# Edge-count slots of four nodes split into two halves of 64 slots and two nodes

**Profile.** The page is one execution under the profiler, slowest core; times in us unless marked ns, Lnnn a source line. Parts: engine busy times, 40 slices in busy tenths (PEclk is TensorE's granted clock), DMA queues, the critical chain, the costliest instruction groups (busy, mean ns, idle before and its releaser), DMA issues.

```text
span 2220.3 us, 27393 instructions
## 1 busy us (share of the span) xinstructions
PE 1414.5 (64%) x9615; PEld 1115.4 (50%) x9615; DVE 1047.1 (47%) x2057; ACT 795.9 (36%) x1230; POOL 1003.0 (45%) x1044
## 2 busy tenths in 40 slices
PE   0246566566666557657656556856776768778877
PEld 0135455455555446546544334645555646566655
DVE  6634545545455545445444544523333335345555
ACT  3122333322333323333334443423333334344444
POOL 4753433444434443444444546054554522555552
PEclk9977887778778778778787767978887878888898
DMA  7435433433333333333333437434444445445553
GB/s 231 99 90 142 123 87 93 131 94 97 111 100 101 101 96 109 110 98 96 98 85 109 136 116 216 130 100 122 131 131 110 135 120 160 113 139 150 137 165 96
DMA packets 320638, 266.99 MB, mean 120 GB/s; under 512 B 32329, under 2 KB 298084, under 8 KB 320500
## 3 DMA queue, kind: packets, MB, share of 16 engines
q1 hardware_dynamic: 272836, 189.44, 29.0%
q0 software_dynamic: 33552, 69.34, 12.4%
q10 hardware_dynamic: 14112, 6.43, 1.0%
HBM read 212.08 MB, written 53.00 MB: 119 GB/s over the span
## 4 chain that ended last, share of the span: by engine, by line
PE 42%; another core or an unknown queue 24%; issue 14%; DVE 13%; ACT 5%; DMA 1%; ACTq 0%; DVEq 0%; SPq 0%
PE pc L1461 14%; PE ps L1305 7%; PE pc L1265 4%; PE ps L904 4%; PE ps L995 3%; DVE Jt L1239 2%; ACT Cb L1277 2%; DVE Kt L1394 2%; DVE Rt L1225 2%; PE ps L1535 2%; PE pc L1261 1%; PE pc L1263 1%; PE ps L1176 1%; DVE RW L1236 1%
## 5 line engine op out<-in xcount | busy, mean ns | idle before, releaser
L879 POOL DMA_INDIRECT Dt<-h_d,idx x624 | 607.2, 973 | 737.3 <-PE ps L904 545.1
L1500 POOL DMA_INDIRECT Dg<-g_d,idx x390 | 370.8, 951 | 429.0 <-PE ps L1535 216.9
L1461 PE MATMUL pc<-Kt,hi 128*128 128x512 f32 (+1 forms) x980 | 426.1, 438 | 52.6 <-issue 25.7
L1461 PE MATMUL pc<-Kt,lo 128*128 128x512 f32 (+1 forms) x980 | 404.3, 416 | 1.1 <-issue 1.0
L1277 ACT ACTIVATE Cb<-pc 128x784 uint8<-128x784 f32 x304 | 242.4, 823 | 270.3 <-remote 183.0
L1265 PE MATMUL pc<-Jt,Rt 128*128 128x196 bf16 x1216 | 176.3, 283 | 246.5 <-ACT Cb L1277 122.0
L1396 ACT ACTIVATE Kt<-Ut 128x2048 fp32r<-128x2048 uint8 (+1 forms) x140 | 253.9, 1820 | 163.4 <-remote 66.0
L1394 DVE CAST Kt<-Ut 128x1536 fp32r<-128x1536 uint8 (+1 forms) x140 | 229.8, 1644 | 91.8 <-remote 41.4
L1265 PEld LDWEIGHTS pc<-Jt,Rt 128*128 128x128 bf16 x1216 | 114.7, 109 | 298.9 <-issue 284.2
L1461 PEld LDWEIGHTS pc<-Kt,hi 128*128 128x128 f32 x980 | 209.0, 213 | 103.2 <-issue 36.4
L1461 PEld LDWEIGHTS pc<-Kt,lo 128*128 128x128 f32 x980 | 207.2, 211 | 39.8 <-issue 2.6
(11 more groups left out here) (162 smaller groups left out, 1644.3 us busy)
## 6 DMA issues: line engine op xcount, KB each, us to landing
Ut<-c_d SPq DMA_DIRECT2D x126, 448.0 KB
Dt<-in_ea SPq DMA_DIRECT2D x208, 192.0 KB
c_d<-Cb SPq DMA_DIRECT2D x38, 784.0 KB
Dq<-in_ea SPq DMA_DIRECT2D x77, 192.0 KB
Dt<-h_d,idx POOLq DMA_INDIRECT x624
g_d<-ht ACTq DMA_DIRECT2D x98, 64.0 KB
r_d<-rt SPq DMA_DIRECT2D x98, 64.0 KB
sp<-g_d SPq DMA_DIRECT2D x14, 448.0 KB
```

What stands on the lines that cost most here:

```text
L879: e.indirect_dma_start(Dt[:, s, t, 0:128], None, h_d, bass.IndirectOffsetOnAxis(idx[:, c:c + 1], 0))\
L1461: last = e.matmul(pc[:, k % AHEAD, 0:n], part[:, q, :], Kt[:, t % NK, j - q0, 0:n], start=(x == 0 and t % 2 == 0 and j == 0 and part is hi ...
L1500: e.indirect_dma_start(Dg[:, s, t, :], None, (g1_d, g2_d)[L], bass.IndirectOffsetOnAxis(idx[:, c:c + 1], 0)).then_inc(s_gg[s], 16)
```

**Old kernel.**

| what | before |
|---|---|
| median of 3 runs | 2216.14 us |
| profiled execution, its time and its span | 2222.46 us, 2220.3 us |
| mean granted TensorE clock | 0.818 |
| busy TensorE / VectorE / ScalarE / GpSimd | 64% / 47% / 36% / 45% |
| shares of the chain that ended last: TensorE / unknown releaser / issue / VectorE / ScalarE | 42% / 24% / 14% / 13% / 5% |

**Reference program.**

```python
h = relu(layernorm(x))
msg = h[dst] @ W_i + h[src] @ W_j + edge_attr @ W_e          # per edge
x = x + segment_sum(edge_weight * msg, dst) + h @ W_self
h = relu(layernorm(x))
for W_l, b_l, W_r in ((W1_l, b1_l, W1_r), (W2_l, b2_l, W2_r)):
    mean = segment_sum(h[src], dst) / max(count(dst), 1)
    h = mean @ W_l.T + b_l + h @ W_r.T                       # relu after the first
x = x + log_softmax(h)
```

**Patch.** The 128 slots of a window are cut into two halves of 64, each with the edges of two nodes. The count operand then has 98 numbers (`49 * node + block`) instead of 196, and each window takes two matmuls, one over partitions 0 to 63 and one over 64 to 127, each with its own weights (64 x 128) and 98 columns, into two PSUM banks. In the 13 weighted blocks the edge weights multiply the 98-wide `J` and not the 128-wide `R`. `Jt` has four buffers instead of three and `Rt` three instead of two. The eviction has as many numbers as before with another order, two nodes of the lower half of each window first and those of the upper half 64 further; `block_flip` and `take` put that order right as they copy, and `take` does it in copies of 128 numbers where one copy of up to 512 was.

```diff
-NJ = 3
-NR = 2
+NJ = 4
+NR = 3
...
-        Jt = sb("Jt", [128, NJ, 8, 196], BF16)
+        Jt = sb("Jt", [128, NJ, 8, 98], BF16)
         Rt = sb("Rt", [128, NR, 16, 128], BF16)
-        RW = sb("RW", [128, 2, 2, 8, 128], BF16)
+        JW = sb("JW", [128, 2, 2, 8, 98], BF16)
...
+                if i >= NJ:
+                    e.wait_ge(s_cm, 2 * (i - NJ + 1))
+                J = Jt[:, i % NJ, :, :]
+                found = e.tensor_tensor(pairs(J), every(ip[:, 0:98], 8), each(keyT[:, 8 * k:8 * k + 8, :], 49),
+                                        ALU.is_equal)
                 if mine:
...
-                    for part, to in ((1, RW[:, m % 2, 0, :, :]), (2, RW[:, m % 2, 1, :, :]), (0, own)):
-                        e.tensor_tensor(pairs(to), pairs(own), each(wpp[:, part, 8 * (m % 4):8 * (m % 4) + 8, :], 64), ALU.mult)
-                if i >= NJ:
-                    e.wait_ge(s_cm, 2 * (i - NJ + 1))
-                e.tensor_tensor(pairs(Jt[:, i % NJ, :, :]), every(ip, 8), each(keyT[:, 8 * k:8 * k + 8, :], 98),
-                                ALU.is_equal).then_inc(s_jr, 1)
+                    for part, to in ((1, JW[:, m % 2, 0, :, :]), (2, JW[:, m % 2, 1, :, :]), (0, J)):
+                        found = e.tensor_tensor(pairs(to), pairs(J), each(wpp[:, part, 8 * (m % 4):8 * (m % 4) + 8, :], 49),
+                                                ALU.mult)
+                found.then_inc(s_jr, 1)
...
-                    dst = pc[:, 2 * (t % 2) + j // 2, 256 * (j % 2):256 * (j % 2) + 196]
-                    J = Jt[:, i % NJ, w, :]
-                    own = Rt[:, i // 2 % NR, w + 8 * (i % 2), :]
+                    products = [Jt[:, i % NJ, w, :]]
                     if mine:
-                        e.matmul(dst, own, J, start=True, stop=False)
-                        e.matmul(dst, RW[:, m % 2, 0, w, :], J, start=False, stop=False)
-                        last = e.matmul(dst, RW[:, m % 2, 1, w, :], J, start=False, stop=True)
-                    else:
-                        last = e.matmul(dst, own, J, start=True, stop=True)
+                        products += [JW[:, m % 2, a, w, :] for a in range(2)]
+                    for a, J in enumerate(products):
+                        for h in range(2):
+                            slot = slice(64 * h, 64 * h + 64)
+                            to = pc[:, 2 * (t % 2) + h, 128 * j:128 * j + 128].rearrange("p (d q) -> p d q", d=2)
+                            last = e.matmul(to[:, :, 0:NB], Rt[slot, i // 2 % NR, w + 8 * (i % 2), :],
+                                            J[slot, :].rearrange("p (d q) -> p d q", d=2),
+                                            start=(a == 0), stop=(a == len(products) - 1))
...
-                o = 32 * (k % 4) + 16 * v
-                dst = Mt[:, :, o:o + 16] if mine else Cb[:, n % 2, :, o:o + 16]
-                src = pc[:, 2 * (t % 2):2 * (t % 2) + 2, :].rearrange("p x (w c) -> p (x w) c", c=256)[:, :, 0:196]
-                e.activation(dst.rearrange("p q (w d) -> p w q d", d=4),
-                             src.rearrange("p w (q d) -> p w q d", d=4), ACT.Copy).then_inc(s_ce, 1)
+                o = 16 * (k % 4) + 8 * v
+                dst = (Mt if mine else Cb[:, n % 2, :, :]).rearrange("p q (h c) -> p h q c", h=2)[:, :, :, o:o + 8]
+                src = pc[:, 2 * (t % 2):2 * (t % 2) + 2, :].rearrange("p h (c q) -> p h q c", c=8)[:, :, 0:NB, :]
+                e.activation(dst, src, ACT.Copy).then_inc(s_ce, 1)
...
-                e.tensor_copy(aT[:, k % 2, 0:n], pc[:, k % AHEAD, 0:n]).then_inc(s_ge, 1)
+                for o in range(0, n, 128):
+                    last = e.tensor_copy(aT[:, k % 2, o:o + 128].rearrange("p (w h d) -> p w h d", h=2, d=2),
+                                         in_order(pc[:, k % AHEAD, o:o + 128]))
+                last.then_inc(s_ge, 1)
```

More of the change, by code:

```diff
@@ L25 @@
 PADN = 6252
+LEADW = 64
 FAR = 30000
@@ L100, in cover_blocks @@
         lo, hi = node_span(1536 * g, min(1536 * g + 1535, EP - 1))
-        hi = min(hi, PADN + 1)
+        hi = min(hi, PADN + 4)
         out.append((lo // 128, min((hi + 127) // 128, NB)))
@@ L107, in cand_start @@
 def cand_start(w):
-    return int(min(max((68 * w - 1030) // 128, 0), NT - NCAND))
-CI, CIO, CI32, CP, CP32, CDUM, CTHR, CT0, CLB, CUB, CC1, CC2 = np.cumsum(
-    [0, 128, 128, 32, 1, 1, 1, NWC, NWC, 1, 1, NWC]).tolist()
+    return int(min(max((68 * w - 996) // 128, 0), NT - NCAND))
+CI, CIO, CI32, CP, CP32, CDUM, CTHR, CN0, CT0, CLB, CUB, CC1, CC2 = np.cumsum(
+    [0, 128, 128, 32, 1, 1, 1, NWC, 2 * NWC, NWC, 1, 1, NWC]).tolist()
 NCON = CC2 + NWC
@@ L136, in constants @@
         t0 = np.array([cand_start(v) for v in w])
-        c[:, CTHR + k] = 4 * w
+        c[:, CTHR + k] = 4 * w + 2
+        c[:, CN0 + 2 * k] = 4 * w
+        c[:, CN0 + 2 * k + 1] = 4 * w + 2
         c[:, CT0 + k] = t0
@@ L146, in layout @@
     srcp = np.concatenate([src, np.zeros(pad, np.int32)])
-    dstp = np.concatenate([dst, np.full(pad, PADN, np.int32)])
+    dstp = np.concatenate([dst, np.full(pad // 2, PADN, np.int32), np.full(pad - pad // 2, PADN + 2, np.int32)])
     ewp = np.concatenate([ew, np.zeros(pad, np.float32)])
@@ L150, in layout @@
     srcf = np.concatenate([srcp, np.zeros(256, np.int32)])
+    ewf = np.concatenate([ewp, np.zeros(256, np.float32)])
+    srcl, dstl, ewl = [np.concatenate([np.full(LEADW, v, a.dtype), a]) for a, v in ((srcf, 0), (dstf, FAR), (ewf, 0))]
     def fold(a):
@@ L157, in layout @@
     chk[:, KA:KA + 832] = dstf[(NT * p)[:, None] + np.arange(832)[None]]
-    chk[:, KB:KB + 831] = dstf[(NT * p)[:, None] + 128 + np.arange(831)[None]]
+    chk[:, KB:KB + 831] = dstf[(NT * p)[:, None] + LEADW + np.arange(831)[None]]
     v = np.minimum(3 * p[:, None] + np.arange(3)[None], NV - 1)
@@ L182, in layout @@
         "dsr": dstp.reshape(NT, 128),
[L183 to L186, removed]
+        "rec": np.ascontiguousarray(np.stack([srcl, dstl], 1).reshape(-1, 1)),
+        "rcw": np.ascontiguousarray(np.stack([srcl, dstl, ewl.view(np.int32)], 1).reshape(-1, 1)),
+        "eww": ewf.reshape(-1, 1),
         "wts": np.concatenate([ws, wm[0:D], wm[D:2 * D], wm[2 * D:], w1l.T, w1r.T, w2l.T, w2r.T], 1),
@@ L235, in build @@
         iota = con[:, CIO:CIO + 128]
-        ip = ps[3][:, :].bitcast(BF16)[:, 0:196]
+        ip = ps[3][:, :].bitcast(BF16)[:, 0:128]
         wpp = ps[3][:, :].bitcast(BF16)[:, 512:704].rearrange("p (a w two) -> p a w two", w=32, two=2)
@@ L320, in build @@
         wewr = wew[:, :, :].rearrange("p k (s three) -> p k s three", three=3)
-        dix, wre, i196 = scope(("dix", [128, NIDX - NT], I32), ("wre", [128, NMW], F32), ("i196", [128, 196], BF16))
+        dix, wre, i128 = scope(("dix", [128, NIDX - NT], I32), ("wre", [128, NMW], F32), ("i128", [128, 128], BF16))
         Mt = sb("Mt", [128, NB, 128], F32)
@@ L357, in build @@
         xb = blocks(A["x"])
-        rec2 = A["rec"].rearrange("(e two) o -> e (two o)", two=2)
+        rec2 = A["rec"][2 * LEADW:, :].rearrange("(e two) o -> e (two o)", two=2)
         def common_sp(e):
@@ L398, in checks @@
                 e.tensor_reduce(wv[:, 31:32], ck1[:, 0:831], AX.X, ALU.add)
-                e.tensor_scalar(ck2[:, 0:831], chk[:, KA:KA + 831], 2, None, ALU.arith_shift_right)
-                link(e, e.tensor_scalar(ck3[:, 0:831], chk[:, KB:KB + 831], 2, None, ALU.arith_shift_right))
+                e.tensor_scalar(ck2[:, 0:831], chk[:, KA:KA + 831], 1, None, ALU.arith_shift_right)
+                link(e, e.tensor_scalar(ck3[:, 0:831], chk[:, KB:KB + 831], 1, None, ALU.arith_shift_right))
                 link(e, e.tensor_tensor(ck1[:, 0:831], ck2[:, 0:831], ck3[:, 0:831], ALU.is_equal))
@@ L749, in slots @@
             e.tensor_scalar(rowid[:, :], dix[:, NT + NV:NT + NV + NG], con[:, CP32:CP32 + 1], None, ALU.add)
-            e.tensor_copy(i196[:, 0:128], iota)
-            link(e, e.tensor_scalar(i196[:, 128:196], iota[:, 0:68], 128.0, None, ALU.add))
-            e.tensor_copy(ps[3][:, 0:98], i196[:, :].bitcast(F32))
+            link(e, e.tensor_copy(i128[:, :], iota))
+            e.tensor_copy(ps[3][:, 0:64], i128[:, :].bitcast(F32))
             e.memset(Dq[:, :, :, 128:129], 1.0)
@@ L762, in field, with halves @@
                 link(e, f(out[:, KW:NWC, :], wewr[:, :, :, c], KW))
+            def halves(t):
+                return t.rearrange("p k (h s) -> p k h s", h=2)
+            node0 = con[:, CN0:CN0 + 2 * NWC].rearrange("p (k h) -> p k h", h=2)
             field(1, wdl, lambda o, t, k: e.tensor_tensor(
[L765 to L769, removed]
+                halves(o), halves(t),
+                node0[:, k:k + o.shape[1], :].unsqueeze(3).broadcast_to([128, o.shape[1], 2, 64]), ALU.subtract))
+            field(0, rows, lambda o, t, k: e.tensor_scalar(o, t, 7, None, ALU.arith_shift_right))
+            link(e, e.scalar_tensor_tensor(wky[:, :, :], wdl[:, :, :], -1.0, wdl[:, :, :], ALU.add, ALU.mult))
```

(16 more changed lines are left out.)

**Estimate beforehand.** No engine was taken as full in the count stage; an in-order interleave bounds it. With the extra buffers, 2216 - 18 - 45 + 15 gave about 2170 us, 8 times in 10 between 2095 and 2250.

**Outcome.** Run time went up by 3.2%.

The changed kernel takes 2292.25 us (median of ten runs, 2285.4 to 2311.8) against 2223.2 us of the kernel before in the same series: ratio 1.032, 95% interval 1.028 to 1.035. It is slower, and the forecast was faster.

A forecast was written before the change was run, and what follows sets the result against it.

The forecast's parts named there:

- The added instructions: Count stage, TensorE: two thousand five hundred more matmuls with as many weight loads, more instructions to bring in, perhaps idle pieces: 10 us.
- The count matmuls were to lose 45 us: Count stage, TensorE: if the halves run side by side, a window takes 100 to 130 ns; about 45 of 175 us go.
- 163 ns a window: Count stage, TensorE: a window's matmul before the change starts each 163 ns, 196 columns at the lower clock.
- the count matmuls' share of the chain of waits: Chain from 300 to 1100 us: count matmuls hold some 14.5%, scaled to the 1200 us count stage about 175 us.
- The idle time without a named releaser: Chain of the count stage: the unknown 23.6%, pieces like the idle 11.41 us, is not touched by the change.
- VectorE's 18 us: Count stage: `Jt` 969 to about 550 ns, weight products 682 to about 540; some 15 to 20 us of the end.
- the smaller copies that put the numbers in order: The smaller copies of `take`: a cost of 5 us.
- The strongest way to slower, 2268 us: Count matmuls: halves don't overlap, window 163 to some 215 ns, 175 us grow by 55; slower by over 1% had 0.20.

**Why the prediction was wrong.**

**The main cause.** The change needs 2464 more matmuls and as many weight loads, and while GpSimd's gathers by index run, a count matmul takes TensorE about as long whatever its size. With the changed kernel's VectorE work and buffers kept, one matmul a window took 2220.41 us, and two matmuls a window of the same columns in all took 2306.49 us: the number, for little else but the order in PSUM differs, costs 86 us. The rest of the change gains 17 us, and 86 less 17 is the measured loss of 69 us, so that the halves' running side by side brought nothing that shows. The price arises beside the gathers. Outside them, two whole matmuls start 56 ns apart and a single one with all the columns 109, which is the same for a window; beside them it is 166 ns and 132, so that the window of two costs 332 ns. The gathers come twelve at a time, with their tail 17.4 us of each 28 or so, and the round from one such burst to the next grew from 27.2 to 28.7 us. With the gathers replaced by plain loads the change is a gain, 1686.2 us against 1722.41 us. The kernel with two whole matmuls a window wasn't run without gathers, so that its whole time there isn't known.

**The added instructions were priced at 10 us, as fetching and idle pieces.** This is the step that failed: the term measured 86 us. Fetching isn't what costs. The queue that brings TensorE's instructions moved 99 packets of 16 KB instead of 79, and the trace has them at a median of 1.0 us each beside the gathers and 1.1 us outside them; with plain loads the same extra instructions came with a gain of 36 us.

**The count matmuls were to lose 45 us by running side by side.** They do so where no gather runs, and more than forecast: at the shortest, eight windows' halves take 0.54 us, against 0.84 us before, and sixteen matmuls of full height 0.89 us. (The forecast set out from 163 ns a window, read from one stretch; outside the gathers the mean was 110.) The Trainium skill, "TensorEngine Tiling (Array Packing)", section "Key Properties", says that different tiles can load weights and multiply in parallel; the trace agrees, with 0.54 us against 0.89. But the gain doesn't reach the end: with both matmuls at full height, where nothing overlaps, the ratio to the kernel before was 1.031, and with the halves side by side 1.032. The forecast turned the count matmuls' share of the chain of waits into a gain as if all of it shrank with the matmul's size; beside the gathers it goes by their number.

**The idle time without a named releaser, 23.6% of the chain, was taken as untouched.** This reading hid the price. Those pieces were waits for TensorE, whose semaphores come late while gathers run: two matmuls recorded at 684.94 us counted up at 696.46. The share of such pieces hardly moved (23.1% after), but TensorE's slow stretch that they mark is where the 2464 matmuls, added to 9615 in the whole kernel, had to be paid.

**VectorE's 18 us came about as far as can be told.** `Jt` went from 969 to 560 ns and the weight products from 682 to 559, near the forecast 550 and 540, and with one matmul a window again the rest of the change measured 17 us faster. The deeper buffers and the smaller copies that put the numbers in order, forecast to cost 5 us, lie inside that sum and weren't measured apart.

**The strongest way to slower, 2268 us, named another mechanism.** It had the halves not overlapping, each paying for its weight load. They overlap, and where they were kept from it the time was about the same. That its figure came nearest to the measured time is luck.

**The clock doesn't explain it.** The mean granted clock fell from 0.818 to 0.776. With two full-height matmuls a window it was 0.799, nearer to the kernel before, and that kernel was as slow as the changed one; with plain loads the changed kernel had the lower clock, 0.896 against 0.906, and was the faster.

**What to carry to other kernels.**

Look at when a semaphore counts up, not only at a matmul's record: where every engine idles for an unnamed releaser and the last matmuls are long "done", it may be TensorE's semaphores that are late. A chain's piece without a name must not be set down as untouched before it is known what it is paid by, since a change that halves sizes and doubles numbers loses wherever the price is by the instruction. In this kernel the gathers by index set that price. With plain loads in their place, which don't do their work, the kernel before came to its dense matmuls 486 us earlier (865.6 us instead of 1351.5): the price itself is a larger matter than any resizing of what runs beside the gathers.

**What the runs showed that was not expected.**

Gathers by index on GpSimd slow TensorE: with twelve of them in 15 us it started some 63 matmuls in 17.4 us, while with plain loads of the same rows' size it started 1745 in 200 us, which is 152 in 17.4 us. The same bytes and packets in the same queue without indices leave it at that speed (1682.74 us against 2160.96 us in all). Beside the slower starts, TensorE's semaphores come up to some 12 us after the records of their matmuls and then in a bunch, those of 24 matmuls within 0.28 us. The Trainium skill, "SBUF — State Buffer", section "SBUF: two separate sides", says that transfers and engines use separate ports and cannot slow each other; for plain loads the trace agrees, with 164 GB/s beside a granted clock of 0.98. The gathers' effect came all the same, and the runs don't tell by which path.
